# Eight-core gated recurrent block with expert MLPs: gate weights loaded in two pieces, neighbour sums on GpSimd, gate and mix in PSUM, state product ahead of the temporal gate

**Profiler page.** One profiled execution on the slowest core, in us unless ns is written; L12 is line 12 of the kernel. 1 busy time (PEld: TensorE's weight loads), 2 busy tenths in 40 slices (PEclk: granted clock), 3 DMA queues, 4 the chain that ended last, 5 costly groups with the idle time before them and its releaser, 6 DMA issues.

```text
span 433.5 us, 5139 instructions; the slowest of 8 cores (423.6 to 433.5 us)
## 1 busy us (share of the span) xinstructions
PE 419.9 (97%) x2006; PEld 355.1 (82%) x2006; DVE 313.8 (72%) x482; ACT 155.4 (36%) x230; POOL 110.8 (26%) x114
## 2 busy tenths in 40 slices
PE   5699999999999999999999999999999999999997
PEld 5587877899999997888888888888888888888886
DVE  4697887666678798947668574778485835987975
ACT  1637745436666413405050423232222424050400
POOL 0791799756808580000000000000000000110000
PEclk9588878867888888899999999999999999999999
DMA  6930502202200002523131222252222222252002
GB/s 163 318 137 21 174 3 97 97 2 97 98 2 0 2 0 98 194 87 108 53 121 41 107 78 97 89 194 97 98 97 97 99 97 98 94 197 98 0 2 97
DMA packets 7755, 39.51 MB, mean 91 GB/s; under 512 B 1074, under 2 KB 1458, under 8 KB 3508
## 3 DMA queue, kind: packets, MB, share of 16 engines
q1 hardware_dynamic: 6340, 29.74, 20.1%
q0 software_dynamic: 1392, 9.44, 6.2%
HBM read 38.14 MB, written 1.05 MB: 90 GB/s over the span
## 4 chain that ended last, share of the span: by engine, by line
PE 85%; DVE 8%; DMA 3%; ACT 2%; issue 1%; SPq 0%; POOL 0%; DVEq 0%
PE psum L166 25%; PE psum L167 25%; PE psum L168 25%; DMA raw<-in_wg 3%; DVE a_lo L1348 2%; PE psum L1639 1%; DVE soma L985 1%; PE psum L1640 1%; PE psum L1641 1%; DVE temporal L985 1%; PE psum L1663 1%; PE psum L1646 1%; PE psum L1647 1%; PE psum L1645 1%; DVE w_lo L989 1%
## 5 line engine op out<-in xcount | busy, mean ns | idle before, releaser
L166 PE MATMUL psum<-a_hi,w_hi 128*128 128x512 f32 (+4 forms) x556 | 208.7, 375 | 1.1 <-DVE a_lo L1348 1.0
L167 PE MATMUL psum<-a_lo,w_hi 128*128 128x512 f32 (+4 forms) x556 | 206.6, 372 | 0.0
L168 PE MATMUL psum<-a_hi,w_lo 128*128 128x512 f32 (+4 forms) x556 | 206.2, 371 | 0.0
L166 PEld LDWEIGHTS psum<-a_hi,w_hi 128*128 128x128 f32 x556 | 111.7, 201 | 18.8 <-DVE a_lo L1348 1.4
L168 PEld LDWEIGHTS psum<-a_hi,w_lo 128*128 128x128 f32 x556 | 111.6, 201 | 16.9
L167 PEld LDWEIGHTS psum<-a_lo,w_hi 128*128 128x128 f32 x556 | 111.7, 201 | 16.6
L737 ACT ACTIVATE a_hi<-psum 128x512 fp32r<-128x512 f32 x48 | 28.3, 597 | 141.0 <-PE psum L168 140.9
L1375 DVE SCALAR_TENSOR_TENSOR a_lo<-psum,a_hi 128x512 fp32r<-128x512 f32 x48 | 32.7, 689 | 59.2 <-ACT a_hi L737 59.1
L504 ACT ACTIVATE w_hi<-raw 128x2048 fp32r<-128x2048 f32 x27 | 51.5, 1909 | 13.9 <-DMA raw<-in_wi,row_at 7.6
L1380 DVE TENSOR_TENSOR w_lo<-raw,w_hi 128x2048 fp32r<-128x2048 f32 x21 | 47.9, 2282 | 0.0
L788 POOL DMA_INDIRECT raw<-in_wi,row_at x4 | 3.9, 971 | 167.2 <-DVE x_prefix L1389 167.2
(11 more groups left out here) (259 smaller groups left out, 460.0 us busy)
## 6 DMA issues: line engine op xcount, KB each, us to landing
raw<-in_swi SPq DMA_DIRECT2D x8, 1024.0 KB, 5.1
raw<-in_swo SPq DMA_DIRECT2D x8, 1024.0 KB, 4.8
raw<-in_g SPq DMA_DIRECT2D x3, 1024.0 KB, 4.9
raw<-in_wg SPq DMA_DIRECT2D x2, 1024.0 KB, 13.4
x<-in_xo SPq DMA_DIRECT2D x1, 1024.0 KB, 8.4
x_prefix<-in_xp SPq DMA_DIRECT2D x1, 1024.0 KB, 14.5
raw<-in_wsoma SPq DMA_DIRECT2D x1, 1024.0 KB, 18.4
raw<-in_wtemp SPq DMA_DIRECT2D x1, 1024.0 KB, 9.5
```

The costliest lines, as they stand in the source:

```text
L166: pe.matmul(out, w_hi, x_hi, start=start, stop=False)
L167: pe.matmul(out, w_hi, x_lo, start=False, stop=False)
L168: return pe.matmul(out, w_lo, x_hi, start=False, stop=stop)
```

**Old kernel.**

| what | value |
|---|---|
| time, median of 3 (lowest to highest) | 434.37 us (433.74 to 434.91) |
| the profiled execution's own time | 435.63 us |
| its span on the slowest core, core 1 | 433.5 us |
| spans of the cores | cores 0 to 5: 431.3 to 433.5 us; core 6: 423.6; core 7: 425.3 |
| mean granted TensorE clock | cores 0 to 5: 0.911 to 0.917; core 6: 0.979; core 7: 0.975 |
| TensorE busy, core 1 | 419.9 us (97%) |
| VectorE, ScalarE, GpSimd busy, core 1 | 313.8, 155.4, 110.8 us |
| granted clock on core 1, 9 to 18 / 60 to 80 / 200 to 300 us | 0.54 / 0.81 / 1.00 |
| DMA on core 1, 0 to 9 / 9 to 18 us | 132 / 320 GB/s |

**Reference program.**

```python
ctx = causal_ema(x, tau_ctx)
wg = sigmoid(concat([x, ctx]) @ Wg.T + bg)
mod = 0.5 + sigmoid(gelu(x @ Wn1.T + bn1) @ Wn2.T + bn2)          # four columns
traces = [causal_ema(x * wg * mod[..., n], tau_raws[n]) for n in range(4)]
temporal = sum(traces[n] * softmax(blend, 0)[n] for n in range(4))
gate = sigmoid(temporal @ Wtemp.T + btemp)
soma = gelu(x @ Wsoma.T + bsoma)
out = (soma * gate) @ Wout.T
x = x + layernorm(out) * gamma + beta
x = x + x @ W1[subject].T + b1[subject]
x = x + zX * second difference over features + zY * second difference over tokens + zR * x * (1 - x)
x = x + weighted sum of three MLPs (512 -> 2048 -> 512, relu)      # two shared, one picked
```

**Modification.** It splits the load of `WGX` in two, puts the own tokens (now four loads) between them, and has ScalarE round the first two weight chunks before the tokens. Three more warm-up matmuls are run. On VectorE `extra_tokens` moves behind the own-context work, and the end of the prefix context (`edge_context`) moves ahead of `context_lo`; `ctx_start` now lives in PSUM in a bank that a modulation overwrites, so that modulation waits for `edge_context`. `side_weights` and `side_biases` go from VectorE to GpSimd, behind the lo part of the `Wout` weights. The sigmoid of the temporal gate and its product with soma stay in the PSUM bank; products that reuse such a bank wait for `mix_lo_done`. The row product is issued ahead of the second half of the temporal gate, and ScalarE rounds its rows ahead of the `W1` weights.

```diff
-WARM_UP = 13
+WARM_UP = 16
+CHUNK_PAIRS = (slice(0, K // 2), slice(K // 2, K))
-    ctx_start, ctx_edge = sb("ctx_start", [P, K]), sb("ctx_edge", [P, K])
+    ctx_edge = sb("ctx_edge", [P, K])
+    ctx_start = psum[:, STATE_BANK, 2 * D:2 * D + K]
...
-        sp.dma_start(x[:, :, OWN], d["xo"]).then_inc(xo_loaded, 16)
-        sp.dma_start(raw_of(WGX)[:], d["wg"][0]).then_inc(wgx_loaded, 16)
+        for i, c in enumerate(CHUNK_PAIRS):
+            sp.dma_start(raw_of(WGX)[:, c, :], d["wg"][0][:, c, :]).then_inc(wgx_loaded[i], 16)
+            if i == 0:
+                for k in range(K):
+                    sp.dma_start(x[:, k, OWN], d["xo"][:, k, :]).then_inc(xo_loaded[k], 16)
...
+        gate_weights_hi(0)
         for k in range(K):
+            act.wait_ge(xo_loaded[k], 16)
             act.activation(xo_hi[:, k, OWN], x[:, k, OWN], ACT.Copy).then_inc(xo_hi_done, 1)
+        gate_weights_hi(1)
...
             soma_part(1, j)
+        act.wait_ge(rows_group, 1)
+        act.activation(u_rows, psum[:, ROW_BANK, :]...).then_inc(rows_hi_done, 1)
         load_table(ACT.Sigmoid, 3)
         act.wait_ge(residual_added, K)
         weight_hi(W1)
...
-            act.activation(gate[:, j, HALF[h]], temp_block(h, j), ACT.Sigmoid, ...)
+            act.activation(at, at, ACT.Sigmoid, ...)
...
         pool.wait_ge(t_lo_ex, 1)
         weight_lo(OUT)
+        side_weights()
+        side_biases()
         weight_lo_by_chunk(W1)
...
         for k in range(K):
             prefix_context(k)
-        extra_tokens()
         dve.wait_ge(cp_done, K)
         chain(dve.tensor_scalar(ctx_start[:, :], ctx_p[:, :, LAST], is_second, None, ALU.mult))
...
-        for k in range(K):
-            context_lo(k)
         dve.wait_ge(co_done, K)
...
         dve.tensor_tensor(ctx_p[:, :, LAST], ctx_start[:, :], ctx_edge[:, :], ALU.add).then_inc(edge_context, 1)
+        for k in range(K):
+            context_lo(k)
+        extra_tokens()
         h1_part(1)
...
-        side_weights()
-        side_biases()
         rows_lo()
...
-            dve.tensor_tensor(soma[...], gate[...], soma[...], ALU.mult).then_inc(mix_done, 1)
+            dve.tensor_tensor(at, at, soma[...], ALU.mult).then_inc(mix_done, 1)
...
             if MOD_BANK[n] == STATE_BANK:
-                pe.wait_ge(co_done, K)
+                pe.wait_ge(edge_context, 1)
...
         wait_lo(pe, TEMP)
-        by_chunk(TEMP, 1, t_hi, t_lo, temp_block, range(K), ...)
         pe.wait_ge(sums_done, 1)
         for k in range(K):
             ... row product, 8 matmuls ...
         last.then_inc(rows_group, 1)
+        by_chunk(TEMP, 1, t_hi, t_lo, temp_block, range(K), ...)
...
-            pe.wait_ge(gate_done, HALVES_AT[0, j])
+            pe.wait_ge(mix_lo_done, HALVES_AT[0, j])
```

More of the change, by code:

```diff
@@ L218, in program @@
     gated_prefix = soma
-    gate = trace0
     trace = (trace0, x_prefix)
@@ L279, in program @@
     bg_loaded, tokens_loaded = sem("bg_loaded"), sem("tokens_loaded")
-    wgx_loaded = sem("wgx_loaded")
+    wgx_loaded = [sem(f"wgx_loaded{i}") for i in range(len(CHUNK_PAIRS))]
     wgx_hi_done, wgx_lo_done = sem("wgx_hi_done"), sem("wgx_lo_done")
@@ L285, in program @@
     xo_ex_hi, xo_ex_lo, mods_read = sem("xo_ex_hi"), sem("xo_ex_lo"), sem("mods_read")
+    side_biased = sem("side_biased")
     sums_done, rows_group = sem("sums_done"), sem("rows_group")
@@ L292, in program @@
     xp_loaded = sem("xp_loaded")
-    xo_loaded = sem("xo_loaded")
+    xo_loaded = [sem(f"xo_loaded{k}") for k in range(K)]
     raw_loaded = [sem(f"raw_loaded{n}") for n in range(RAW_SLOTS)]
@@ L544, in _, with gate_weights_hi @@
         act.activation(flat(blend_exp[:]), flat(blend_w[:]), ACT.Exp).then_inc(act_setup, 1)
-        act.wait_ge(xo_loaded, 16)
+        def gate_weights_hi(i):
+            act.wait_ge(wgx_loaded[i], 16)
+            for k in range(K)[CHUNK_PAIRS[i]]:
+                act.activation(w(WGX)[0][:, k, :], raw_of(WGX)[:, k, :], ACT.Copy).then_inc(wgx_hi_done, 1)
+        gate_weights_hi(0)
         for k in range(K):
+            act.wait_ge(xo_loaded[k], 16)
             act.activation(xo_hi[:, k, OWN], x[:, k, OWN], ACT.Copy).then_inc(xo_hi_done, 1)
-        act.wait_ge(wgx_loaded, 16)
-        for k in range(K):
-            act.activation(w(WGX)[0][:, k, :], raw_of(WGX)[:, k, :], ACT.Copy).then_inc(wgx_hi_done, 1)
+        gate_weights_hi(1)
         act.wait_ge(xp_loaded, 16)
@@ L561, in _ @@
         h1_part(1)
-        act.wait_ge(extras_x, 1)
-        act.activation(xo_hi[:, :, 0:EX], x[:, :, 0:EX], ACT.Copy).then_inc(xo_ex_hi, 1)
         load_table(ACT.Sigmoid, 1)
@@ L580, in _ @@
         sigmoid_wg(2)
+        act.wait_ge(extras_x, 1)
+        act.activation(xo_hi[:, :, 0:EX], x[:, :, 0:EX], ACT.Copy).then_inc(xo_ex_hi, 1)
         weight_hi(SOMA)
@@ L625, in _ @@
             soma_part(1, j)
+        act.wait_ge(rows_group, 1)
+        act.activation(u_rows, psum[:, ROW_BANK, :].rearrange("p (j n) -> p j n", j=K), ACT.Copy).then_inc(rows_hi_done, 1)
         load_table(ACT.Sigmoid, 3)
@@ L635, in _ @@
         ins.then_inc(x_beta, 1)
-        act.wait_ge(rows_group, 1)
-        act.activation(u_rows, psum[:, ROW_BANK, :].rearrange("p (j n) -> p j n", j=K), ACT.Copy).then_inc(rows_hi_done, 1)
         weight_hi(wi_tile(0))
@@ L642, in gate_part @@
             act.wait_ge(temp_group, HALVES_AT[h, j])
-            act.activation(gate[:, j, HALF[h]], temp_block(h, j), ACT.Sigmoid, bias=col("btemp", j)).then_inc(gate_done, 1)
+            at = temp_block(h, j)
+            act.activation(at, at, ACT.Sigmoid, bias=col("btemp", j)).then_inc(gate_done, 1)
         def mixed_part(h, j):
             act.wait_ge(mix_done, HALVES_AT[h, j])
-            act.activation(mix_hi[:, j, HALF[h]], soma[:, j, HALF[h]], ACT.Copy).then_inc(mix_hi_done, 1)
+            act.activation(mix_hi[:, j, HALF[h]], temp_block(h, j), ACT.Copy).then_inc(mix_hi_done, 1)
         gate_part(0, 0)
@@ L881, in _, with side_weights, side_biases @@
                 .then_inc(b1_loaded, 16)
+        def side_weights():
+            pool.wait_ge(residual_added, K)
+            pool.wait_ge(mods_read, D)
+            left, right = side_raw[:, :, 0:P], side_raw[:, :, P:2 * P]
+            src = raw_of(W1)
+            pool.tensor_tensor(left[:, :, 1:P], src[:, :, P + 1:2 * P], src[:, :, 3 * P:4 * P - 1], ALU.add)
+            pool.tensor_tensor(right[:, :, 0:P - 1], src[:, :, 2 * P:3 * P - 1], src[:, :, 1:P], ALU.add)
+            pool.tensor_tensor(left[:, :, 0:1], src[:, :, P:P + 1], src[:, :, P:P + 1], ALU.add)
+            pool.tensor_tensor(right[:, :, P - 1:P], src[:, :, 3 * P - 1:3 * P], src[:, :, 3 * P - 1:3 * P], ALU.add)\
+               .then_inc(side_summed, 1)
+        def side_biases():
+            inner, outer = b1[:, 1:K - 1], b1_beside[:].rearrange("p s k -> p (s k)")[:, K - 1:K + 1]
+            edges = identity[:, 0:P:P - 1]
+            pool.wait_ge(b1_loaded, 16 * (1 + SIDES))
+            pool_chain(pool.tensor_tensor(side_bias[:, :], inner, outer, ALU.subtract))
+            pool_settled()
+            pool_chain(pool.tensor_tensor(side_bias[:, :], side_bias[:, :], edges, ALU.mult))
+            pool_settled()
+            pool_chain(pool.tensor_tensor(side_bias[:, :], side_bias[:, :], outer, ALU.add))
+            pool_settled()
+            pool_chain(pool.tensor_tensor(side_bias[:, :], side_bias[:, :], inner, ALU.add))
+            pool_settled()
+            pool.tensor_tensor(side_bias[:, :], side_bias[:, :], col("zx").to_broadcast([P, SIDES]), ALU.mult).then_inc(side_biased, 1)
         pool.wait_ge(t_lo_ex, 1)
         weight_lo(OUT)
+        side_weights()
+        side_biases()
         weight_lo_by_chunk(W1)
@@ L1040, in _ @@
         for k in range(K):
-            dve.wait_ge(xo_loaded, 16)
+            dve.wait_ge(xo_loaded[k], 16)
             if k == K - 1:
@@ L1058, in _ @@
         dve.tensor_tensor(ctx_p[:, :, LAST], ctx_start[:, :], ctx_edge[:, :], ALU.add).then_inc(edge_context, 1)
+        for k in range(K):
+            context_lo(k)
+        extra_tokens()
         h1_part(1)
-        dve.wait_ge(xo_ex_hi, 1)
-        dve.tensor_tensor(xo_lo[:, :, 0:EX], x[:, :, 0:EX], f(xo_hi[:, :, 0:EX]), ALU.subtract).then_inc(xo_ex_lo, 1)
         def prefix_modulation():
@@ L1197, in _ @@
                 prefix_modulation()
+                dve.wait_ge(xo_ex_hi, 1)
+                dve.tensor_tensor(xo_lo[:, :, 0:EX], x[:, :, 0:EX], f(xo_hi[:, :, 0:EX]), ALU.subtract).then_inc(xo_ex_lo, 1)
             if k == 1:
@@ L1265, in mix @@
             dve.wait_ge(soma_done, HALVES_AT[h, j])
-            dve.tensor_tensor(soma[:, j, HALF[h]], gate[:, j, HALF[h]], soma[:, j, HALF[h]], ALU.mult).then_inc(mix_done, 1)
+            at = temp_block(h, j)
+            dve.tensor_tensor(at, at, soma[:, j, HALF[h]], ALU.mult).then_inc(mix_done, 1)
         def mixed_part(h, j):
             dve.wait_ge(mix_hi_done, HALVES_AT[h, j])
```

(15 more changed lines are left out.)

**Estimate beforehand.** TensorE, busy 97% of the span, was taken to bound the slowest core, by its few waits and its clock. Only the start counted: 434.4 - 4 = 430.4 us; predicted 430.3 us, between 426.5 and 432.8.

**Effect.** New time over old: 0.9615, so faster.

The changed kernel takes 417.83 us (median of 4 executions, 417.17 to 428.42), the kernel before 434.06 us beside it: a ratio of 0.9615, 95% interval 0.9584 to 0.9646. That is 16.2 us less where 4 were forecast, and outside the range of 426.5 to 432.8. The profiled execution took 418.31 us, its longest span is 416.5 us on core 1. In some executions two or more cores of a die are granted a lower clock than the rest; a core whose mean is under 0.95 is called a low core here, and each comparison says of which cores or executions it is.

What follows compares the result with a forecast made beforehand.

Steps and rivals of the forecast that it cites:

- The start: Kernel start: TensorE begins near 10.4 instead of 14.36 us, 4.0 us earlier; VectorE's chain also moves by about 4.2 us.
- Where the clock is 0.81 until a fixed moment: Slowest core, context half of the gate: both chains moving about 4.2 us is worth 3.4 to 4.2 us at the end.
- I count nothing for them there: Neighbour sums and row product remove 6.9 us of waiting on core 6 alone, not the slowest; counted as nothing on core 1.
- Nor for the PSUM mix: Gate and its product with soma kept in PSUM: no gain counted.
- The way to the other side: Six loads delay prefix tokens, GpSimd's sums delay W1 weights: 2 us lost on each side, 436 us; chance of slower 0.05.
- The new wait for the end of the prefix context: Modulation reusing the bank of the start state: costs three operations of about 0.2 us, hidden behind waiting for the second h1.

**Why the prediction named the right waits and a quarter of the gain.**

**Main cause of the outcome.** The 16.2 us have two sources. About 10 us are waits taken away, with the short stretch of half clock behind the one in the middle: 4.4 at the start and about 6 in the middle, where VectorE's neighbour sums and its gate-times-soma product (the mix) collided with GpSimd's subtractions. About 6 us are clock: in the kernel before some cores, two to eight of them, are mostly held at a granted clock of about 0.81 from 25 to 185 us (as the profile shows it) and set the time, and in the changed kernel mostly none is. Such a core is called low here (mean clock under 0.95). Executions without a low core put numbers on it: before 427.8 us, with the new start alone 423.4, with the middle of the change alone 420.5 (one execution), with all of it 416.3 to 417.4. What is left of 434.1, 6.3 us, is the low cores. The whole change was not run on the chip of the first three of these figures; the cores at the high clock of the kernel before, 423.05 us there, 423.1 and 424.25 on two other chips, say how far chips differ where no core is low.

**The start: its size was right, its steps only in part.** It was said that TensorE would begin near 10.4 instead of 14.36 us, behind three roundings that start when the weights land at 8.6, and that VectorE's chain, freed of 4.3 us, would let it keep about 4.2 us. TensorE began at 9.99 us on the slowest core, and the new start alone was worth 4.4 us on two chips. But the weights were being rounded at 6.55 us already, and only the first token chunk, from 9.30 us, was waited for. VectorE's first lo part of h1 came 3.6 us earlier there, out of three terms: 4.3 us of extra tokens gone, 1.1 us won because the start state of the context, written to PSUM, takes 0.23 instead of 1.32 us, and 1.7 us lost because the prefix scans began at 20.66 instead of 18.94 us, the prefix tokens coming later. The last two stood in no term of the 4.2, and it is luck that they partly cancel. That both chains are needed was shown from the other side: with 40 warm-up products instead of 13 and nothing else TensorE began at full clock behind a gap of 0.9 us on core 0, but VectorE's chain was as before, and executions without a low core took 428.7 against 427.8 us.

**"Where the clock is 0.81 until a fixed moment": the step that failed.** The slowest core of one profiled execution was taken as the core that would set the time after the change too, with its clock. But that clock was no given: after the change the same core had a mean of 0.983 instead of 0.911. Where the premise did hold, so did the forecast: in the two executions of the whole change in which two cores stayed low, it took 428.4 and 430.1 us, and 430.3 was forecast. What the step left out is the 6.3 us that went with the low cores, and with them the 6 us in the middle. Count the executions with a low core, on the two chips of the later runs (the chip on which cores 0 to 3 were low in all kernels is left out). The gap is that of one profiled execution of each kernel, over its cores:

| kernel | cold gap ahead of the first gate product | executions with a low core |
|---|---|---|
| before | 6.0 to 8.3 us | 7 of 7 and 8 of 13 |
| whole change, start undone | 6.1 to 8.2 us | 3 of 4 |
| whole change | 0.9 to 2.8 us | 1 of 4 |
| whole change, mix back in SBUF | 1.5 to 3.4 us | 2 of 5 |
| whole change, row product back | 1.5 to 4.6 us | 0 of 4 |
| before, new start alone | 1.3 to 3.2 us | 0 of 4 |
| before, 40 warm-up products | 0.6 to 2.2 us | 1 of 10 |

With the long gap 18 of 24, with the short one 4 of 27; the four executions in the section on the result add 1 of 4 for the whole change. Here 1.00 is the level of 2.4 GHz and 0.50, at which the first gate products ran before, that of 1.2 GHz. In the last row nothing but the gap was changed, on the chip where the kernel before stood at 8 of 13; a difference as large as 1 of 10 against 8 of 13 comes by chance about three times in a hundred. So the short gap makes the low clock rarer, as far as these counts go, but it does not decide it: in the profile before, cores 6 and 7 had gaps of 7.0 and 7.9 us and stayed high. How a gap of TensorE at 7 to 14 us leads to 0.81 from 25 us on was not tried and stays open. The Trainium skill, "TensorE: Matmul & The Clock Gate", section "Part 1: The HAM clock gate", describes a limiter that takes a whole die to 13/16 of the clock once three of its cores run dense products, and says to budget for that clock in a kernel on all cores. The level agrees (0.81), the rest only in part. In one execution of the kernel before and one of the whole change with the start undone all four cores of a die had a mean of 0.80 to 0.83 over the whole span (462.98 and 465.91 us). But low cores came in pairs too (only cores 6 and 7 in one execution), the clock mostly came back to 1.00 while the load went on, and with the short gap most executions had all eight cores near 1.00, TensorE being 97% busy in the profiled one.

**"I count nothing for them there": wrong with it.** It was argued that the 6.9 us wait behind the neighbour sums was on a core that does not set the time. Once no core was low it was on most cores and set the time: in the profiled executions with the sums still on VectorE it was 5.3 to 6.9 us on seven of eight cores with 40 warm-up products, and on five of eight with the new start alone. Which cores have it is decided by GpSimd. In five profiled executions with the sums on VectorE, 40 cores in all, the wait was 5.3 to 6.9 us on the 17 cores on which GpSimd subtracted for 15.3 us in one piece, and at most 1.1 us on the other 23, on which it paused for ScalarE's rounding of the W1 weights; on the 17 all five bias operations of VectorE took 1.2 us each, on the others the first two or more took 0.16 us. A core at 0.81 is one of the 23: its TensorE and ScalarE come late, GpSimd pauses, and VectorE is done in time. The middle of the change was worth 7.3 us by itself in the one execution without a low core (6.0 us on the cores at the high clock), and core 6 lost 14.0 us in all.

**"Nor for the PSUM mix": wrong, and the cause inside the middle is not what the wait's name says.** Moving the sums to GpSimd alone gained nothing: cores at the high clock took 424.0 us against 424.25. The wait at the rank-8 product went, and on the core looked at 3.1 us of waits for the mix came, because GpSimd's subtractions, now later, lay beside VectorE's mix, whose operations took 1.5 us there and 0.43 on core 6 before; one stretch more at a granted clock of 0.66 took most of the rest. With the mix put back into SBUF in the whole change the kernel took 422.5 instead of 416.3 us. With the sums put back on VectorE the cores at the high clock took 415.9 instead of 412.1 us, and with the row product put back 416.1 against 416.4 us, no difference. So the sums' move is worth nothing without the mix in PSUM and about 4 us with it. The new start with the mix in PSUM and the early row product was at 415.9 us where the new start alone was at 419.9, on the same chip and its cores at the high clock: 4.0 us without the sums' move. The early row product was put back only in a kernel with the sums on GpSimd, so its share in these 4.0 us stays open. The Trainium skill, "SBUF — State Buffer", section "Who interferes with whom", says that a VectorE instruction with two SBUF inputs contends with a GpSimd instruction that reads SBUF, and one with at most one SBUF input outside its two-port modes does not. By that rule, the traces agree: gate and soma both in SBUF 1.50 us, gate in PSUM 0.43 us, both beside GpSimd's subtractions.

**The way to the other side did not come.** It was feared that more loads would delay the prefix tokens, that GpSimd's extra sums would delay the W1 weights, and that the kernel would take 436 us. The prefix tokens did come later on core 1 (rounded from 20.66 instead of 18.32 us) and cost VectorE's chain the 1.7 us named above and TensorE a wait of 0.8 us for their lo part; no wait of TensorE for the W1 weights shows on cores 1 and 6 after the change. The new wait for the end of the prefix context was 0.2 us, hidden but for that, as was said.

**What to carry to other kernels.**

Read the granted clock of every core, and of more than one execution, before taking the slowest core's waits as the ones that count: a wait on the faster cores is the next limit as soon as the clock rises. Try to fill or shorten a cold gap of TensorE ahead of its long dense stretch even where nothing downstream gets earlier, and count low executions over ten or more before believing it. When work moves to GpSimd, look at what VectorE does beside its new place, and keep one of its two operands in PSUM.

**What the runs showed of the hardware that was not expected.**

With only 27 warm-up products added, executions with a low core fell from 8 of 13 to 1 of 10 on one chip. Another chip held cores 0 to 3 at 0.86 to 0.91 in every execution of four kernels, and had the kernel before at 447.5 us: whole-kernel times from different chips are not to be set side by side.

An operation of VectorE on 128x2 elements with both inputs in SBUF takes 0.16 us alone and 1.2 us beside GpSimd's subtractions of weights. A chain of five such operations made most of the longest wait in the middle of the kernel.

A core can be granted half the clock while TensorE counts as busy. This is core 1 after the change; core 6 had 1.00 there. The clock fell at about 82 us, behind a stretch in which the products of the carried sums (16 columns) stood in groups of eight between those of 260, and it came back at about 88 us; in between products of 256 columns took 0.41 instead of 0.28 us. Core 1 ended 6.9 us after core 6, the spread of cores that is left. This stretch cost about 3.4 us of it, an estimate from 10 us at 0.66, and a wait of 2.6 us for the first lo part of h1, which core 6 does not have, the greater part of the rest.

```profile
80.00:90.00 10.00, 10.00 (x61) 10.00 (x60) 6.67 (x26) 5.76 (x11) 7.67 (x10) 0.66 0.02 1
```
